# A three-layer graph attention network with a routed FFN: a fifth of twenty edge tiles summed in two parts

### Which function is being tuned?

```python
def _gat_layer(x, W, attn_l, attn_r, bias, src, dst, num_heads, head_dim, use_elu):
    z = (x @ W).reshape(N, num_heads, head_dim)
    el = jnp.sum(z * attn_l, axis=-1)
    er = jnp.sum(z * attn_r, axis=-1)
    e = jax.nn.leaky_relu(el[src] + er[dst], NEG_SLOPE)
    m = jax.ops.segment_max(e, dst, num_segments=N)
    ex = jnp.exp(e - m[dst])
    denom = jax.ops.segment_sum(ex, dst, num_segments=N)
    alpha = ex / denom[dst]
    msg = alpha[:, :, None] * z[src]
    out = jax.ops.segment_sum(msg, dst, num_segments=N)
    ...
x = x + three layers of it on layernorm(x), heads (12, 12, 1)
x = x + top-2-of-8 expert FFN on layernorm(x)
```

### What was edited?

Place 10 of the ring of 20 joins the split tiles in layers 0 and 1: five tiles of twenty are taken apart there instead of four. Place 10 is the first tile of its group, whose third tile, 12, is split as before. The counts of waits and the numbers of the `parts` buffers follow from `SPLIT`; five of the six buffers are in use in these layers. Layer 2 stays as it is.

```diff
-SPLIT = ((2, 7, 12, 17), (2, 7, 12, 17), (1, 4, 7, 11, 14, 17))
+SPLIT = ((2, 7, 10, 12, 17), (2, 7, 10, 12, 17), (1, 4, 7, 11, 14, 17))
```

### What does the profiler show before the change?

How to read it: one execution, slowest core, us unless ns; L and a number is a source line. 1 busy time by engine, 2 the same in 40 slices (tenths; PEclk the granted TensorE clock), 3 DMA queues, 4 the chain that set the end, 5 groups by cost and what they waited for, 6 DMA issues and landing times.

```text
span 2786.2 us, 52258 instructions
## 1 busy us (share of the span) xinstructions
PE 2556.5 (92%) x13226; PEld 1799.2 (65%) x13229; DVE 2066.1 (74%) x3936; ACT 1201.6 (43%) x2565; POOL 1504.9 (54%) x1528
## 2 busy tenths in 40 slices
PE   2997999999999979999999999789999998679998
PEld 1886666666668866666666688556565555467776
DVE  6776999999997769999999877466666666853332
ACT  1223555565654435665666544233333334511111
POOL 1004777777731147777777312477777772124443
PEclk9998999999999989999999999899999998979999
DMA  6445999999967879999999688899999999967776
GB/s 214 172 165 203 328 339 328 328 335 340 332 244 205 207 218 333 344 351 343 348 341 345 213 219 213 233 331 328 334 331 342 327 335 335 366 140 145 144 146 117
DMA packets 199341, 763.40 MB, mean 274 GB/s; under 512 B 41889, under 2 KB 58033, under 8 KB 198542
## 3 DMA queue, kind: packets, MB, share of 16 engines
q0 software_dynamic: 127632, 604.14, 66.2%
q1 hardware_dynamic: 53790, 108.21, 13.0%
q10 hardware_dynamic: 17760, 48.79, 4.4%
HBM read 640.01 MB, written 133.45 MB: 278 GB/s over the span
## 4 chain that ended last, share of the span: by engine, by line
PE 65%; DVE 10%; DMA 9%; POOL 5%; issue 4%; ACT 3%; SPq 2%; ACTq 1%; DVEq 0%; POOLq 0%
PE PS L1065 40%; PE PS L984 7%; DMA arena<-table,src_k 6%; PE PS L1188 5%; POOL arena L677 4%; PE PS L1177 4%; PE PS L986 4%; PE PS L1038 2%; SPq L498 2%; PE PS L1161 1%; POOL W L677 1%; DVE arena L1371 1%; DVE arena L1349 1%; DVE arena L1370 1%; PE PS L969 1%
## 5 line engine op out<-in xcount | busy, mean ns | idle before, releaser
L677 POOL DMA_INDIRECT arena<-table,src_k x945 | 948.2, 1003 | 297.6 <-issue 213.3
L1065 PE MATMUL PS<-arena,S 128*128 128x384 f32 x2016 | 724.1, 499 | 4.7 <-DVE arena L1512 4.5
L1512 DVE TENSOR_TENSOR arena<-arena,PS 128x768 f32<-128x768 f32 x630 | 575.4, 947 | 0.9 <-ACT arena L827 0.9
L1065 PEld LDWEIGHTS PS<-arena,S 128*128 128x128 f32 x2016 | 373.5, 191 | 216.3 <-issue 14.1
L677 POOL DMA_INDIRECT W<-table,src_k x300 | 307.1, 1024 | 93.2 <-issue 64.3
L623 POOL DMA_DIRECT2D table<-arena x75 | 41.5, 554 | 556.9 <-DVEq L1393 381.3
L1065 PE MATMUL PS<-arena,S_weighted 128*128 128x384 f32 (+1 forms) x840 | 305.8, 506 | 22.2 <-DVE S_weighted L1518 21.9
L1065 PE MATMUL PS<-parts,S 128*128 128x384 f32 (+2 forms) x1164 | 288.4, 370 | 41.1 <-DVE parts L1533 23.4
L835 ACT ACTIVATE apart<-iota_row,dst_k 128x128 f32<-128x128 f32 x830 | 260.1, 389 | 5.0 <-PE PS L1065 0.3
L786 ACT ACTIVATE parts<-arena 128x780 fp32r<-128x780 f32 x126 | 107.2, 851 | 299.9 <-DVE arena L1512 252.1
L1065 PEld LDWEIGHTS PS<-parts,S 128*128 128x128 f32 x1164 | 192.9, 189 | 62.1 <-issue 51.8
(11 more groups left out here) (295 smaller groups left out, 4441.1 us busy)
## 6 DMA issues: line engine op xcount, KB each, us to landing
arena<-mixed SPq DMA_DIRECT2D x63, 384.0 KB, 3.6
table<-arena POOLq DMA_DIRECT2D x50, 396.0 KB, 3.3
local_b<-local SPq DMA_DIRECT2D x123, 160.0 KB, 6.1
mixed<-sums ACTq DMA_DIRECT2D x50, 384.0 KB
arena<-table SPq DMA_DIRECT2D x50, 384.0 KB, 4.8
arena<-table,src_k POOLq DMA_INDIRECT x945, 5.9
table<-arena POOLq DMA_DIRECT2D x25, 384.5 KB, 4.7
out<-last_bias POOLq DMA_DIRECT2D x25, 384.0 KB, 6.3
```

The lines of the kernel that those rows point to most:

```text
L677: nc.gpsimd.indirect_dma_start(edge_row(l, k % U)[:, 0:table_width(l)], None, table[l][:, :], bass.IndirectOffsetOnAxis(src_k[:, k:k + 1]. ...
L1065: o = nc.tensor.matmul(flat[:, bass.ds(bank + 512 * c, n)], onehot, row[:, c * HALF:c * HALF + n], start=False, stop=True, skip_group_chec ...
L1512: nc.vector.tensor_tensor(z, z, a, ALU.mult).then_inc(s_msg, 1)
```

### What were the times without the change?

| what | value |
|---|---|
| median of three runs | 2793.49 us (2787.82 to 2799.57) |
| profiled execution, its own time | 2787.82 us |
| profiled execution, span | 2786.2 us |
| PE busy | 2556.5 us (92%) |
| DVE busy | 2066.1 us (74%) |
| POOL busy | 1504.9 us (54%) |
| ACT busy | 1201.6 us (43%) |

### Did it help?

The kernel now needs 0.65% more time.

The kernel with the change took 2814.41 us (2810.08 to 2819.71, four runs) against 2794.26 us before: 1.0065 times as long, interval 1.0042 to 1.0089. A later set of four runs gave 2812.73 us against 2798.30 us, 1.0060 (1.0041 to 1.0079). Over 21 runs of each kernel the medians are 2811.16 and 2794.73 us. So it is slower, by some 17 us. The profiled execution after has a span of 2803.7 us, against 2786.2 us.

A forecast was written before the change was run, and what follows sets the result against it. The prediction took the gathers to bound the edge sweeps, TensorE close behind, so the steady part stayed unchanged and only the tails of two layers shrank, 4 to 5 us each: -9 us, 2784 us, 2770 to 2803 in 8 of 10 cases.

The forecast's parts named there:

- The pacer: Edge sweeps of layers 0 and 1: per 20 tiles gathers take 26.4 us, TensorE 25.7 us, VectorE 24.1 us.
- the steady part keeps its length: Edge sweeps of layers 0 and 1: with gathers pacing, the steady part gets no longer and TensorE only waits more.
- The tail: After a layer's last gather is issued, TensorE works off a backlog, of which 4 to 5 us per layer can go.
- TensorE's saving: 42 tiles in layers 0 and 1 at 0.42 us each, 18 us off TensorE; in full, 2775 us, if TensorE paces.
- The way to a slower kernel: TensorE waits at tile 10 for a late VectorE: 17 us lost, 2810 us; chance of over 0.5% slower 0.17.

### Why was the prediction wrong?

It forecast 2784 us, 2770 to 2803, and a gain of 9 us; the kernel took 2814.41 us.

- **The main cause.** In the edge sweeps of the two layers with 12 heads the indirect gathers set the pace, and a gather that is issued while VectorE runs the 0.96 us subtraction of a split tile, which has two SBUF inputs, is held: it ends 0.82 us after the subtraction's end, so that it takes up to 1.75 us instead of 0.95. The split of a fifth tile adds such a subtraction. Gathers held this way in the two layers went from 67 to 105, and what they lost from 36.9 to 48.5 us (109 and 48.2 us in a second trace). The added subtraction alone held 31 gathers by 12.9 us (36 by 17.0 us in the second trace), the old ones no more than before. With the added subtraction replaced by an operation of the same length (960 ns) that reads one input from PSUM, and every wait, copy and matmul left alone, the slowdown fell from 1.0065 to 1.0021; with all subtractions of the two layers so replaced the kernel took 2764.38 us instead of 2814.41, with five tiles split all the same. (The replaced operations have the length of the subtractions and leave the low parts out.)
- **A rule that bears on it** stands in the Trainium skill, "SBUF — State Buffer", section "Who interferes with whom": a VectorE instruction with two SBUF inputs contends with a GpSimd instruction that reads SBUF. The traces agree, by 0.95 us becoming up to 1.75 us under an operation of 128x780 with two SBUF inputs and not under one of the same size with one. The same section reports a probe in which a two-input `tensor_tensor` did not stall a GpSimd-issued DMA; for the indirect gathers here, which take their row numbers from `src_k` in SBUF, the measurement says otherwise and decides.
- **The pacer** was named rightly: gathers first, TensorE close behind. None of the 337 gathers between 350 and 800 us before the change was preceded by a gap above 0.31 us.
- **The step that failed** is "the steady part keeps its length": the added work on VectorE was taken to cost the gathers nothing, and the two stretches in which they run grew by 10.0 us. The gather's mean of 1.03 us was taken as its price. It was a mixture: most took 0.95 us, and in layer 0 alone 34.5 us were drawn out on top, 23.9 us of it under subtractions. A spread from 0.95 to 1.75 us in instructions of one form should have been asked for its cause; then an added subtraction on VectorE is a charge on the pacer.
- **The tail** was to give 4 to 5 us per layer. TensorE's end behind the last gather came 1.2 us nearer in layer 0 (20.5 to 19.3 us) and 1.3 us in layer 1 (22.7 to 21.3 us). TensorE idled instead: its waits that ended with a low part grew from 8.6 to 16.3 us in 450 us. The longest of them, 3.54 us, ended behind 4.45 us in which VectorE itself waited for a gather.
- **TensorE's saving** of 18 us was out of reach while another engine paced. With no gather held, five split tiles ran at 0.9895 of before and four at 0.9933, 0.4% or 11 us apart. Gathers paced most of those two kernels too (gaps above 0.34 us between them came to 10.2 and 20.3 us of some 1070), so the full size of the saving stays open.
- **The way to a slower kernel** that the prediction named, VectorE late and TensorE waiting at tile 10, gave 2810 us. That it lies near the result is luck, as it is not the main cause: with only the added subtraction replaced TensorE still waited 7.8 us in 450 us for that operation, and most of the loss was gone. VectorE's load alone is not free, though: an idle 0.96 us operation of VectorE per twenty tiles, without the second SBUF input, made the kernel before 1.0024 times as long (1.0008 to 1.0040), and in its trace the old subtractions held gathers for 44.2 us, not 36.9 us.
- **What stays open.** The same idle operation with two SBUF inputs cost no more (1.0033, 1.0019 to 1.0047), since the old subtractions then held gathers for less (28.2 us, beside 16.0 us under the idle operation). An added operation holds gathers and also shifts all others against VectorE's groups, and what the shift does differed from kernel to kernel: the holds under the old subtractions went from 36.9 us to 28.2, 44.2, 35.6 and 31.2 us. So a hold cannot be priced alone. With only the added subtraction replaced they cost 37.0 us, as before, and still 0.21% was lost; why is not shown. Nor is all of the time found: the two gather stretches grew by 10.0 us in one trace of the change and 8.1 us in the other, where the ratios of the times, 1.0065 and 1.0060, stand for 18 and 17 us.

### What carries over to other kernels?

Where GpSimd's indirect gathers pace a stage, count VectorE's operations with two SBUF inputs in it before adding one, and look at the longest gather beside the median: 1.75 against 0.95 us was there to be read before the change. Work moved off TensorE to such an operation can slow a kernel in which TensorE is 97% busy. Here the form of the operation, one input from PSUM, was worth more (2814 to 2764 us) than how many tiles are split (11 us). That is what the hold costs, not a gain in hand: the operations that read PSUM compute no low part, and a true subtraction with one input in PSUM was not tried.

### What did the runs show of the hardware?

- A held gather ends 0.82 us (0.81 to 0.95) after the operation that holds it. One that began before the subtraction, even by 0.01 to 0.08 us, went on undisturbed at 0.95 us.
- The conversion L1459 (uint8 to bf16, one SBUF input) drew some gathers out too, by up to 0.24 us each, 10.0 us in layers 0 and 1 before the change, when it began 0.3 to 0.55 us into the gather. The section "SBUF: two separate sides" of the Trainium skill's page "SBUF — State Buffer" names a VectorE operation "in a 2-port perf mode" as one that takes the shared port pair too, and says that whichever starts first gets the pair for the whole instruction. Here the conversion started second and the gather was drawn out all the same, so the measurement agrees with the first part at most; which mode this one ran in no trace here shows.
- Holds come in rows: at 587.42, 593.46 and 599.51 us, one per group of VectorE, since a gather drawn out to 1.74 us, one to 1.18 us (under the conversion L1459) and two of 0.95 us, with their gaps of 0.30 us, last as long as the group, 6.04 us. Four gathers are done in that time, and VectorE takes five tiles.
